# A graph layer with a key lookup on one core: scatter destinations copied a step sooner, the first node tile's products before the second's transposes, late weights loaded in pieces

**Profiler page.** One profiled execution on the slowest core, in us unless ns is written; L12 is line 12 of the kernel. 1 busy time (PEld: TensorE's weight loads), 2 busy tenths in 40 slices (PEclk: granted clock), 3 DMA queues, 4 the chain that ended last, 5 costly groups with the idle time before them and its releaser, 6 DMA issues.

```text
span 1938.1 us, 26429 instructions
## 1 busy us (share of the span) xinstructions
PE 1714.9 (88%) x5204; PEld 789.8 (41%) x5204; DVE 1431.9 (74%) x3470; ACT 1086.1 (56%) x1769; POOL 1357.1 (70%) x1180
## 2 busy tenths in 40 slices
PE   7859999999999999999759898989798989889787
PEld 3324444444444444444335353534353434444321
DVE  2167888888888888887386878778687868788854
ACT  2167999999999999999423333333333333333322
POOL 2076888888888888887237577767776777677775
PEclk9989999999999999999979999999898989899899
DMA  8396888888888888887449799999997999899997
GB/s 307 124 308 129 170 169 169 169 169 170 169 170 169 170 168 169 169 169 160 64 177 408 292 401 367 408 349 398 370 402 298 388 381 395 314 388 355 384 387 307
DMA packets 175545, 515.10 MB, mean 266 GB/s; under 512 B 21871, under 2 KB 33006, under 8 KB 175312
## 3 DMA queue, kind: packets, MB, share of 16 engines
q0 software_dynamic: 144992, 473.51, 78.5%
q1 hardware_dynamic: 28032, 36.13, 5.3%
q10 hardware_dynamic: 2416, 4.46, 0.7%
HBM read 453.77 MB, written 60.23 MB: 265 GB/s over the span
## 4 chain that ended last, share of the span: by engine, by line
PE 51%; DVE 15%; issue 13%; ACT 8%; DMA 4%; POOL 3%; SPq 1%; ACTq 0%; DVEq 0%; POOLq 0%
PE bank L968 18%; PE bank L1202 15%; PE bank L1195 4%; PE bank L870 4%; ACT wide L1089 4%; PE bank L920 4%; DVE wide L1118 3%; PE bank L1179 3%; DVE wide L1157 3%; POOL wide L563 3%; DMA wide<-in_w_du,w 2%; PE bank L930 2%; DVE wide L846 2%; ACT wide L1100 1%; DMA wide<-in_ea_t 1%
## 5 line engine op out<-in xcount | busy, mean ns | idle before, releaser
L563 POOL DMA_INDIRECT wide<-in_w_du,w x620 | 660.8, 1066 | 292.4 <-issue 145.7
L968 PE MATMUL bank<-wide 128*128 128x512 f32 x1240 | 598.8, 628 | 115.9 <-ACT wide L663 112.7
L1202 PE MATMUL bank<-w,wide 128*128 128x512 f32 x1344 | 614.1, 600 | 0.0
L846 DVE SCALAR_TENSOR_TENSOR wide<-wide,w 128x512 f32<-128x512 f32 x620 | 435.6, 749 | 99.0 <-DMA wide<-in_w_du,w 89.7
L663 ACT ACTIVATE wide<-ident,w 128x128 f32<-128x128 f32 x640 | 236.9, 399 | 464.2 <-DVE wide L846 458.0
L968 PEld LDWEIGHTS bank<-wide 128*128 128x128 f32 x1240 | 234.5, 199 | 440.7 <-ACT wide L663 223.3
L1202 PEld LDWEIGHTS bank<-w,wide 128*128 128x128 f32 x1344 | 242.7, 190 | 304.5 <-issue 304.3
L1060 POOL DMA_INDIRECT agg_d<-wide x168 | 287.0, 1708 | 67.2 <-issue 26.5
L1046 POOL DMA_INDIRECT wide<-P_d,wide x168 | 200.9, 1196 | 125.2 <-DVE wide L1132 75.0
L1157 DVE SCALAR_TENSOR_TENSOR wide<-wide 128x1024 f32<-128x1024 f32 (+1 forms) x172 | 206.6, 1201 | 62.0 <-ACT wide L1089 61.6
L1086 ACT ACTIVATE wide<-wide 128x1024 f32<-128x1024 f32 (+1 forms) x172 | 177.2, 1031 | 91.8 <-DVE wide L1118 85.3
(11 more groups left out here) (108 smaller groups left out, 1387.9 us busy)
## 6 DMA issues: line engine op xcount, KB each, us to landing
wide<-in_w_du,w POOLq DMA_INDIRECT x620, 6.8
agg_d<-wide POOLq DMA_DIRECT2D x22, 256.0 KB, 10.6
wide<-in_ea_t SPq DMA_DIRECT2D x84, 64.0 KB, 3.2
wide<-in_x SPq DMA_DIRECT2D x20, 256.0 KB, 6.6
wide<-agg_d SPq DMA_DIRECT2D x20, 256.0 KB, 7.4
w1a<-in_W SPq DMA_DIRECT2D x4, 1024.0 KB, 10.6
wide<-P_d,wide POOLq DMA_INDIRECT x168, 4.3
wide<-Q_d,wide POOLq DMA_INDIRECT x168, 3.8
```

The source lines that it names most:

```text
L563: pool.indirect_dma_start(out=ring[k], out_offset=None, in_=w_du, in_offset=bass.IndirectOffsetOnAxis(ap=idx[:, s, j:j + 1], axis=0), boun ...
L846: dve.scalar_tensor_tensor(junk[:, j % 2, :], ring[j % RING][:, 0:D], prob[:, s, h, k:k + 1], xc[:, s, :], ALU.mult, ALU.mult, accum_out=i ...
L968: pe.matmul(banks[s][0:R, :], dg[:, j % DSLOTS, 0:R], ring[j % RING][:, D:2 * D], start=(j == 0), stop=(j == PICKS - 1)).then_inc(f_pe, 1)
L1202: last = pe.matmul(Wb[t % 2][0:R, :], hT[:, t % 2, k, 0:R], w2[:, k, :], start=(k == 0), stop=(k == KC - 1))
```

**Starting point.**

- median of 3 runs: 1938.94 us (1937.55 to 1940.21)
- the profiled execution, its own time: 1940.02 us
- its span in the profile: 1938.1 us
- TensorE busy: 1714.9 us (88%)
- VectorE busy: 1431.9 us (74%)
- GpSimd busy: 1357.1 us (70%)
- ScalarE busy: 1086.1 us (56%)

**Computes.**

```
x_n   = layernorm(x)
h     = mish(concat[x_n[src], x_n[dst], edge_attr] @ W1 + b1)      # per edge
m     = mish(h @ W2 + b2)                                          # per edge
agg   = segment_sum(m, dst)                                        # per node
u     = mish(concat[x_n, agg] @ W3 + b3)
x     = x + layernorm(x_n + u @ W4 + b4) * gamma + beta
q     = layernorm(x) @ Wq + bq                                     # 8 heads of 128
s1,s2 = scores of both halves of q against 256 keys each; top 8 of each, top 8 of the 64 sums
inner = x_q . w_down[indices];  vals = relu(inner) * softmax(scores)
out   = x + sum over heads and picks of vals * w_up[indices]
```

**Modification.** Three edits. The copy of the scatters' destinations for tiles t and t+1 (t even) moves from the end of VectorE's step t+8 to the end of its step t+7, with the same waits. In the start of the node stage TensorE takes the first tile's products with the lower half of W3 before the transposes of the second tile. The five large weights, of 6 MB together, are no longer loaded whole after the fifth load of edge attributes: the five small ones stay there, and each large one comes in four pieces, one behind each of the next 20 loads of edge attributes.

```diff
+        WCHUNKS = 5 * KC
...
-                act.wait_ge(c_wlate, 160)
+                act.wait_ge(c_wlate, 16 * (5 + WCHUNKS))
...
-                dve.wait_ge(c_wlate, 160)
+                dve.wait_ge(c_wlate, 16 * (5 + WCHUNKS))
...
-                pe.wait_ge(c_wlate, 160)
+                pe.wait_ge(c_wlate, 16 * (5 + WCHUNKS))
...
                 node_T(0, first)
+                node_w3(0, first)
                 node_T(1, second)
-                node_w3(0, first)
                 node_w3(1, second)
...
                     for g in range(5):
                         load(g, 0)
 
-                    for dst_, src_ in ((w3x[:, :, :], W3[0:D, :]), (w3a, W3[D:2 * D, :]), (w4, W4), (wq[:, :, :], Wq)):
-                        sp.dma_start(dst_, src_.rearrange("(k p) n -> p k n", p=128)).then_inc(c_wlate, 16)
-                    sp.dma_start(keys[:, :], keys_t).then_inc(c_wlate, 16)
                     sp.dma_start(bqc[:, :], bq_cols).then_inc(c_wlate, 16)
                     for dst_, v in ((b3b, b3), (b4b, b4), (gab, gamma), (beb, beta)):
                         sp.dma_start(dst_[:, :], v.rearrange("(a n) -> a n", a=1).to_broadcast([128, D]))\
                           .then_inc(c_wlate, 16)
-                    with sp.Fori(0, (ET // 2 - 5) // 2) as j:
-                        load(5, j)
-                        load(6, j)
-                    for g in range(5 + 2 * ((ET // 2 - 5) // 2), ET // 2 + 3):
+                    for c in range(WCHUNKS):
+                        load(5 + c, 0)
+                        m, k = c // KC, c % KC
+                        if m < 4:
+                            dst_, src_ = ((w3x, W3[0:D, :]), (w3a, W3[D:2 * D, :]), (w4, W4), (wq, Wq))[m]
+                            sp.dma_start(dst_[:, k, :], src_[128 * k:128 * (k + 1), :]).then_inc(c_wlate, 16)
+                        else:
+                            part = slice(k * 2 * NKEYS, (k + 1) * 2 * NKEYS)
+                            sp.dma_start(keys[:, part], keys_t[:, part]).then_inc(c_wlate, 16)
+                    with sp.Fori(0, (ET // 2 - 5 - WCHUNKS) // 2) as j:
+                        load(5 + WCHUNKS, j)
+                        load(6 + WCHUNKS, j)
+                    for g in range(5 + WCHUNKS + 2 * ((ET // 2 - 5 - WCHUNKS) // 2), ET // 2 + 3):
                         load(g, 0)
...
-                        if c % 2 == 0 and in_range(c - 8, i):
-
-                            t, k = c - 8, (c - 8) % 4
+                        if c % 2 == 1 and in_range(c - 7, i):
+
+                            t, k = c - 7, (c - 7) % 4
                             for r in range(2):
                                 need(dve, e_sc[r], 16 * (t // 2 - 1 + 2 * i))
                             goal = dsti if plain else sidx
```

**After the run.** New time over old: 1.0061, so slower.

The change made the kernel slower: 1953.32 us (median of 5 runs, 1945.78 to 1954.13) beside 1938.94 us before. The ratio is 1.0061, with a 95% interval of 1.0045 to 1.0078. The profiled execution took 1945.78 us (span 1943.8 us), so its trace shows less of the loss than the median has.

The account below looks back on a forecast made before the run. The prediction took TensorE's pace to bound the pairs of tiles; savings of 12.5 + 2.4 + 0.5 = 15.4 us gave 1923.5 us, range 1919 to 1930.

Parts of the forecast that it names:

- The pairs between go at TensorE's pace, which the change leaves alone: Edge stage: between the three places of change, pairs of tiles go at TensorE's pace, untouched; no gain or loss counted.
- VectorE waits in order for scatters not yet landed: Edge stage, earlier copy: waits of 0.3 us in each of 84 pairs give 25 us back, 1948 us; slower, chance 0.03.
- The stall at the late weights, 12.5 us: Edge stage, late weights' loading: TensorE's idling and half-clock matmuls vanish, 13.0 us, less 0.5 for DMA load: 12.5 us saved.
- The tail, 2.4 us: End of edge stage: last scatters go sooner by 2.7 us, of which TensorE's filler may keep 0.3: 2.4 us saved.
- The first node tile's products ahead, 0.5 us: Node stage start: first tile's products start some 1.5 us sooner, chain runs through both tiles; 0.5 us saved, mostly clock.

**Why the prediction was wrong.**

**The main cause.** The copy of the scatters' destinations, moved one step earlier, waits in VectorE's program order for the scatter three tiles back. It stands only 7.0 us behind that scatter's issue, where the copy before stood 11.3 to 11.5 us behind it. Beside the 512 KB pieces of Wq, which the same change had put into this stage, scatters land after up to 7.2 us instead of 5.0. VectorE then waits, its steps shift against GpSimd's, and a pair of tiles, after which the stage's pattern repeats, goes from 9.69 us to 10.06 us on average and stays there until the stage ends. It stays because GpSimd falls behind: between 400 and 850 us the copy stands 5.2 us behind the scatter's issue (median), so that scatters landing after their usual 5.0 us make it wait again, with no late one among them. With the copy put back the kernel took 1929.98 us; with the copy as early but one tile at a time, which waits for the scatter four tiles back (11.3 to 12.1 us before it), 1923.46 us; with the copy as changed but pieces of at most 256 KB, 1922.82 us; with the full change, 1953.32 us.

**"The pairs between go at TensorE's pace, which the change leaves alone": this step failed.** The average of GpSimd on the page (70%) hid that the pairs go at GpSimd's pace. From 300 to 850 us its instructions of a pair in the kernel before took 7.86 us (two scatters at 1.71 us, two gathers of P at 1.19, two of Q at 1.02), and each stood 0.305 us behind the one before it, six times: 7.86 + 1.83 = 9.69 us, the pair's whole time. Every gap of GpSimd was 0.30 or 0.31 us. It had no free time with which to catch up. After the change the same sum is 8.23 + 1.83 = 10.06 us, again the whole pair: the scatters a little shorter (1.67 us), the gathers of Q longer (1.29 us).

Why those grew is seen in the two timelines. Before, GpSimd (the six instructions of a pair) and VectorE at 600 to 620 us:

```profile
602.08 1.31 POOL L1046 DMA_INDIRECT wide<-P_d,wide  x1 [0.30 <-issue]
603.69 1.02 POOL L1046 DMA_INDIRECT wide<-Q_d,wide  x1 [0.31 <-issue]
605.02 1.68 POOL L1060 DMA_INDIRECT agg_d<-wide  x1 [0.30 <-DVE wide L1132]
607.00 1.05 POOL L1046 DMA_INDIRECT wide<-P_d,wide  x1 [0.30 <-DVE wide L1165]
608.36 1.03 POOL L1046 DMA_INDIRECT wide<-Q_d,wide  x1 [0.31 <-issue]
609.69 1.71 POOL L1060 DMA_INDIRECT agg_d<-wide  x1 [0.30 <-issue]
```

```profile
601.24 1.23 DVE L1157 SCALAR_TENSOR_TENSOR wide<-wide 128x1024 f32<-128x1024 f32 x1 [0.34 <-ACT wide L1089]
602.38 0.68 DVE L1118 TENSOR_TENSOR wide<-bank,b 128x512 f32<-128x512 f32 x1
```

After, at 600 to 630 us:

```profile
607.52 1.61 POOL L1067 DMA_INDIRECT agg_d<-wide  x1 [0.30 <-issue]
...
610.80 1.84 POOL L1053 DMA_INDIRECT wide<-Q_d,wide  x1 [0.31 <-issue]
...
616.36 1.94 POOL L1053 DMA_INDIRECT wide<-Q_d,wide  x1 [0.30 <-issue]
618.61 1.68 POOL L1067 DMA_INDIRECT agg_d<-wide  x1 [0.31 <-issue]
```

```profile
610.51 1.23 DVE L1164 SCALAR_TENSOR_TENSOR wide<-wide 128x1024 f32<-128x1024 f32 x1 [0.35 <-ACT wide L1096]
612.61 0.17 DVE L1172 COPY wide<-dsti 128x2 int32 x1 [0.87 <-DMA agg_d<-wide]
...
616.17 1.23 DVE L1164 SCALAR_TENSOR_TENSOR wide<-wide 128x1024 f32<-128x1024 f32 x1 [0.30 <-ACT wide L1096]
...
623.73 0.17 DVE L1172 COPY wide<-dsti 128x2 int32 x1 [1.89 <-DMA agg_d<-wide]
```

The two copies after stand 5.1 us behind the scatters issued at 607.52 and 618.61 us. Before, a gather of P began every other time late in VectorE's product of 1.23 us and took 1.33 us instead of 1.05 (means from 300 to 850 us); a gather of Q never began inside one and took 1.02. After, 40 of 109 gathers of Q began inside that product, with 0.71 us of it left on average, and took 1.62 us. The Trainium skill, "SBUF — State Buffer", section "Who interferes with whom", says that a VectorE instruction with two SBUF inputs contends with a GpSimd instruction that reads SBUF, and that the order of issue decides which of two blocks the other. The trace agrees in that a gather which begins just behind the start of that product is 0.8 to 0.9 us longer than a free one, and ends 0.9 us behind the product's end.

In GpSimd's own row all of the 0.37 us a pair stands in longer instructions, and none in gaps. VectorE's wait comes in through the shift that puts its product on the gathers: with the wait taken away (copy put back, or one tile at a time) the longer gathers were gone too. What the wait would cost a pair if the two never met, no run shows.

**"VectorE waits in order for scatters not yet landed" stood in the prediction as the way to slower, with 3 chances in 100 and 0.3 us a pair.** The mechanism and its trigger were named rightly and the price nearly: 0.37 us. The odds failed, and the only ground given for them was the step above, that the pairs go at TensorE's pace. What a landing costs beside other loads could be read before: the kernel before had a scatter that took 8.8 us at 130 us, while the whole late weights were loaded, and one that took 7.9 us at 886 us, behind the node rows' loads (median of the stage 5.0). Both are more than the 7.0 us that the early copy leaves. And the wait was priced as one that goes when its cause goes: 50.2 of the 54.2 us of waits came behind 305 us, when the last piece had been issued (302.9 us). With all late weights in pieces of 256 KB or less but a single one of 1 MB, at 351 us, the pairs were slow for the 500 us behind it, and the kernel took 1946.94 us, against 1926.07 us with the copy that waits for an older scatter.

**The stall at the late weights, 12.5 us: right.** The full change issued the scatter of tile 24, of 168, 12.7 us sooner; the other kernels with the weights in pieces issued it 11.1 to 13.4 us sooner. The traces don't give it closer than that: with the earlier copy alone, which keeps the stall, that scatter came 2.4 us later than before.

**The tail, 2.4 us: right in kind, in most kernels too small.** In four of the six kernels with the earlier copy, the full change among them, 3.8 to 4.1 us were gained between VectorE's last product and the first node sum (27.2 to 27.5 us, before 31.3). In the other two it was 2.3 and 2.5 us: TensorE's last eight products in front of that sum took 5.41 us there instead of 3.71. In the one of the two with a load of 1 MB and the copy of two tiles the granted clock was 0.66 over the first 3 us of them, with the full change 1.00. With the earlier copy alone the last scatter was issued 1.7 us behind VectorE's last product, before 4.6: 2.9 us, where 2.7 had been forecast. The rest came from TensorE, whose pause ahead of the node products was shorter: those 16 products took 6.88 us in that kernel, before 8.02, and the granted clock in the 3 us around their start was 1.00, before 0.58.

**The first node tile's products ahead, 0.5 us: nothing.** With the copy put back and this order kept, the same distance was 31.3 us, as before. The products start sooner but at a lower rate, 5.40 us for the first eight where 3.70 us is the time at full clock, and the chain still goes through the second tile's (chain of waits of that kernel):

```profile
939.35 5.40 PE bank L871 x8
...
945.87 3.71 PE bank L871 x8
```

**The sum.** In the traces of the full change and of the kernel before, 12.7 us are gained by tile 24 and 3.9 us at the tail, and the first node sum is still 9.6 us late (977.53 us, before 967.92): 26.2 us were lost in the pairs. The medians of the two kernels lie 14.4 us apart, so that some 31 us would have been lost in the executions without a trace, if they gained the same elsewhere; where those 5 us lie no trace shows. In the kernel with the whole change and pieces of at most 256 KB nothing was lost: its scatter of tile 24 came 13.4 us sooner, its tail was 4.0 us shorter, its first node sum came 17.1 us sooner, and its median was 17.4 us below that of the kernel before (1940.17 us in the runs beside it). So the forecast of 1923.5 us was near the time of that kernel, by terms that came out as 13.4 and 4.0 and nothing instead of 12.5, 2.4 and 0.5; it was not the time of this one.

**What to carry to other kernels.**

A wait that is moved earlier in an in-order engine has to be priced against the worst landing of what it waits for, not the median, and against what the same change adds to the queues; with two edits in one change, look for the one that makes the other's slack too small. Before calling an engine free, add its busy time and its fixed gaps over one period in the stage itself: an engine whose sum is the period can't recover from a single delay, and a single late transfer then costs something in every later step. Where a buffer of indices is copied for two tiles at a time, copying one at a time asks for an older transfer and buys a step of room for one more copy of 0.16 us.

**What the runs showed of the hardware that was not expected.**

A stage of this kernel has two ways to run, each kept up for hundreds of microseconds with the same instructions: 9.69 us a pair, every pair within 0.04 us of it, and 10.06 us on average, with single pairs of 9.3 to 11.3 us. One scatter that landed 1.5 us too late for the copy (at 360 us, beside a load of 1 MB) took it from the first to the second, and it did not come back in the 500 us that followed.

A scatter of 128 rows of 2 KB landed in 5.0 us in the median, in up to 6.4 us beside pieces of 256 and 128 KB, in up to 7.2 us beside pieces of 512 KB, in up to 8.4 us beside a load of 1 MB, and in up to 8.8 us beside the five whole late weights of 1 and 2 MB. The Trainium skill, "DMA: Bandwidth & Descriptors", section "Queues, rings and completion order", says that each DMA engine takes turns between the queues it has work for, a packet at a time; no run here shows those turns.
